# Who makes the high part of the scaled inputs in the first layer's experts

**Profile.** How to read it: one execution, slowest core, us unless ns; L and a number is a source line. 1 busy time by engine, 2 the same in 40 slices (tenths; PEclk the granted TensorE clock), 3 DMA queues, 4 the chain that set the end, 5 groups by cost and what they waited for, 6 DMA issues and landing times. The chain is left out here.

```text
span 2765.9 us, 52487 instructions
## 1 busy us (share of the span) xinstructions
PE 2392.1 (86%) x18157; PEld 2116.1 (77%) x18157; DVE 1702.3 (62%) x3875; ACT 1162.9 (42%) x2307; POOL 1390.2 (50%) x1255
## 2 busy tenths in 40 slices
PE   3399999997088885999999999746999999999999
PEld 2278888887088884777878778645999999999998
DVE  6477777776366773666666666435555555555555
ACT  1055555554066662555555555422333333333333
POOL 2444454543556674677777776522343333333433
PEclk9699999996599997999999999857999999999999
DMA  3355554541255453222222222220000000000001
GB/s 100 107 116 118 115 121 111 117 100 78 97 197 187 175 178 93 62 68 73 63 68 64 67 72 59 52 70 23 18 13 15 17 11 17 17 11 17 17 11 48
DMA packets 142805, 205.11 MB, mean 74 GB/s; under 512 B 43236, under 2 KB 123948, under 8 KB 137004
## 3 DMA queue, kind: packets, MB, share of 16 engines
q1 hardware_dynamic: 123116, 167.00, 22.0%
q0 software_dynamic: 19520, 35.91, 4.6%
HBM read 109.76 MB, written 26.87 MB: 49 GB/s over the span
## 5 line engine op out<-in xcount | busy, mean ns | idle before, releaser
L1969 POOL TENSOR_TENSOR e_hid_s<-e_hid,e_hid_s 128x512 fp32r<-128x512 f32 (+1 forms) x231 | 271.5, 1175 | 537.7 <-ACT e_hid_s L2029 537.7
L865 POOL TENSOR_SCALAR a_prob<-a_prob,a_row_inv 100x361 f32<-100x361 f32 x256 | 310.2, 1213 | 180.1 <-DVE a_row_inv L913 175.4
L1998 DVE TENSOR_TENSOR e_hid<-e_sg,e_ps_u 128x512 f32<-128x512 f32 (+1 forms) x231 | 145.6, 630 | 385.8 <-ACT e_sg L2022 320.7
L61 PE MATMUL e_ps_g<-all_x_s,e_w_s 128*128 128x512 f32 (+1 forms) x1386 | 325.5, 370 | 31.0 <-POOL e_w_s L1961 31.0
L1982 DVE SCALAR_TENSOR_TENSOR all_acc<-e_ps_d,e_wt,all_acc 128x256 f32<-128x256 f32 x825 | 343.0, 475 | 1.2 <-PE e_ps_d L61 1.2
L61 PEld LDWEIGHTS e_ps_d<-e_w_s,e_hid_s 128*128 128x128 f32 x2475 | 325.3, 190 | 12.2 <-POOL e_hid_s L1969 2.0
L61 PE MATMUL e_ps_d<-e_w_s,e_hid_s 128*128 128x256 f32 x2475 | 332.6, 282 | 1.4 <-POOL e_hid_s L1969 1.4
L61 PE MATMUL e_ps_u<-all_x_s,e_w_s 128*128 128x512 f32 (+1 forms) x1386 | 321.0, 367 | 0.0
L436 DVE TENSOR_REDUCE a_neg_max<-a_ps_e 100x1 f32<-100x361 f32 x512 | 248.0, 526 | 71.8 <-PE a_ps_e L619 70.9
L61 PEld LDWEIGHTS e_ps_g<-all_x_s,e_w_s 128*128 128x128 f32 x1386 | 241.2, 190 | 54.4 <-POOL e_w_s L1961 31.1
L61 PEld LDWEIGHTS e_ps_u<-all_x_s,e_w_s 128*128 128x128 f32 x1386 | 253.9, 188 | 31.8
(11 more groups left out here) (220 smaller groups left out, 4530.4 us busy)
## 6 DMA issues: line engine op xcount, KB each, us to landing
w_w<-in_w SPq DMA_DIRECT2D x40, 1024.0 KB, 6.9
a_ks<-a_kl SPq DMA_DIRECT2D x256, 90.5 KB
a_ks<-a_kt_s SPq DMA_DIRECT2D x256, 90.2 KB, 3.0
e_w<-in_we SPq DMA_DIRECT2D x33, 384.0 KB, 3.0
a_ctx<-in_ctx POOLq DMA_DIRECT2D x32, 361.0 KB, 3.5
a_ks<-a_kt_s POOLq DMA_DIRECT2D x128, 90.2 KB, 2.9
a_ctx<-in_ctx SPq DMA_DIRECT2D x32, 361.0 KB, 3.3
a_qs<-q_parts SPq DMA_DIRECT2D x96, 100.0 KB, 4.1
```

Source lines behind the costliest of these rows:

```text
L61: ins = nc.tensor.matmul(out, x, y, start=first and n == 0, stop=last and n == len(parts) - 1)
L865: nc.gpsimd.tensor_scalar(prob[n % 6][:, 0:NK], prob[n % 6][:, 0:NK], row_inv[:, b % 2, h:h + 1], None, ALU.mult).then_inc(n_ready, 1)
L1969: nc.gpsimd.tensor_tensor(hid_s[q][1][:, 0:cols], hid[q][:, 0:cols], hid_s[q][0][:, 0:cols].bitcast(F32), ALU.subtract).then_inc(hid_low, 1)
L1998: nc.vector.tensor_tensor(hid[q][:, 0:cols], sg[q][:, 0:cols], ps_u[q][:, 0:cols], ALU.mult).then_inc(hid_ready, 1)
```

**Starting point.**

| what | value |
|---|---|
| median of 3 runs | 2761.9 us |
| the profiled execution | 2767.59 us, its span 2765.9 us |
| stage of the first layer's experts | about 761 to 1056 us of the span |
| 770 to 1050 us: TensorE, waiting for h_s before the first product | 37.2 us in 17 waits, 2.7 at most |
| 770 to 1050 us: GpSimd, waiting for y before the store | 84.8 us in 19 waits |
| 770 to 1050 us: ScalarE, waiting for the second product before the weights' casts | 72.9 us in 18 waits |
| the cast of h_t on VectorE (L1634), 20 times | shortest 426 ns, median 6103, longest 6190 |
| the low parts of the hidden values on VectorE (L1645), 40 times | shortest 1211 ns, median 1218, longest 4965 |
| first run of four subtractions of GpSimd (775.67 us) | 10.17 us; a cast of VectorE in it 0.92 us, the subtraction behind it 2.78 us |
| the later runs of four | about 9.4 us each |
| one tile of TensorE without waits | 5.95 + 0.60 + 5.93 us (first product, transposes, second product) |
| start of one run of GpSimd to the next | 907.92 to 922.68 us: 14.76 us |

**Reference program.**

```python
eid = jnp.argmax(feats @ centroids.T, axis=1)
xhat = (feats - mu) * jax.lax.rsqrt(var + EPS)
for e in range(E):                      # 8 experts, 256 -> 1024 -> 256
    mask = (eid == e).astype(feats.dtype)[:, None]
    h = xhat * gamma[e] + beta[e]
    y = feats + jax.nn.relu(h @ w1[e] + b1[e]) @ w2[e] + b2[e]
    alpha = jax.nn.sigmoid(feats @ centroids[e])[:, None]
    out = out + mask * (alpha * y + (1.0 - alpha) * feats)
```

**Modification.** ScalarE makes the high part of the scaled inputs (h_s, part 0), between its ReLU operations of the second half of a tile and its cast of that half. VectorE keeps the scaling and the low part. Its order in a step becomes: low part of the first half of the hidden values of j+1, scaling of j+2, low part of the scaled inputs of j+2, low part of the second half of the hidden values of j+1, result of j. The semaphores are split to match (scaled, h_high, h_ready).

```diff
--- before.py
+++ after.py
@@ -1542,8 +1542,8 @@
         ps_t = [m.ps(f"ps_t{j}") for j in two]
         ps_u = [m.ps(f"ps_u{j}") for j in range(4)]
         ps_y = [m.ps(f"ps_y{j}") for j in range(H2)]
-        (t_done, h_ready, u_done, hid_ready, hid_high, hid_low, y_done, y_ready) = (
-            m.sem(n) for n in ("t_done", "h_ready", "u_done", "hid_ready", "hid_high", "hid_low",
+        (t_done, scaled, h_high, h_ready, u_done, hid_ready, hid_high, hid_low, y_done, y_ready) = (
+            m.sem(n) for n in ("t_done", "scaled", "h_high", "h_ready", "u_done", "hid_ready", "hid_high", "hid_low",
                                "y_done", "y_ready"))
         xs_loaded = [m.sem(f"xs_loaded{j}") for j in two]
         b2_loaded = m.sem("b2_loaded")
@@ -1622,34 +1622,37 @@
 
                 dve.wait_ge(t_done, j + 1)
                 if later(j, 1):
-                    dve.wait_ge(h_ready, j * 3)
+                    dve.wait_ge(h_ready, j)
+                    dve.wait_ge(h_high, j)
                 if later(j, 2):
                     dve.wait_ge(u_done, (j - 1) * 4)
                 for c in range(DC):
                     ins = nc.vector.tensor_scalar(h_t[:, c, :], ps_t[p][:, c * SLOT_TILE:(c + 1) * SLOT_TILE],
                                                   affine[p][:, FC + c:FC + c + 1],
                                                   affine[p][:, FC + DC + c:FC + DC + c + 1], ALU.mult, ALU.add)
-                ins.then_inc(h_ready, 1)
-                dve.wait_ge(h_ready, j * 3 + 1)
-                nc.vector.tensor_copy(h_s[p][0][:, :, :], h_t[:, :, :]).then_inc(h_ready, 1)
-                dve.wait_ge(h_ready, j * 3 + 2)
+                ins.then_inc(scaled, 1)
+
+            def h_low_part(j, p):
+                dve.wait_ge(h_high, j + 1)
                 nc.vector.tensor_tensor(h_s[p][1][:, :, :], h_t[:, :, :], h_s[p][0][:, :, :].bitcast(F32),
                                         ALU.subtract).then_inc(h_ready, 1)
 
-            def hid_low_parts(j, p):
-                if later(j, 2):
+            def hid_low_part(j, p, i):
+                if i == 0 and later(j, 2):
                     dve.wait_ge(y_done, (j - 1) * H2)
-                for i in two:
-                    dve.wait_ge(hid_high, j * 2 + i + 1)
-                    of_i = slice(i * FC // 2, (i + 1) * FC // 2)
-                    nc.vector.tensor_tensor(hid_s[p][1][:, of_i, :], hid[p][:, of_i, :],
-                                            hid_s[p][0][:, of_i, :].bitcast(F32), ALU.subtract).then_inc(hid_low, 1)
+                dve.wait_ge(hid_high, j * 2 + i + 1)
+                of_i = slice(i * FC // 2, (i + 1) * FC // 2)
+                nc.vector.tensor_tensor(hid_s[p][1][:, of_i, :], hid[p][:, of_i, :],
+                                        hid_s[p][0][:, of_i, :].bitcast(F32), ALU.subtract).then_inc(hid_low, 1)
 
             def tile(j, half, p):
+                if exists(j + 1):
+                    hid_low_part(j + 1, 1 - p, 0)
                 if exists(j + 2):
                     scale_in(j + 2, p)
+                    h_low_part(j + 2, p)
                 if exists(j + 1):
-                    hid_low_parts(j + 1, 1 - p)
+                    hid_low_part(j + 1, 1 - p, 1)
                 if later(j, 2):
                     dve.wait_ge(stored[p], half * 16)
                 dve.wait_ge(b2_loaded, (j + 1) * 16)
@@ -1657,8 +1660,11 @@
                     dve.wait_ge(y_done, j * H2 + s + 1)
                     nc.vector.tensor_tensor(y[p][:, s, :], ps_y[s][:, 0:D], b2[p][:, :], ALU.add).then_inc(y_ready, 1)
             scale_in(0, 0)
+            h_low_part(0, 0)
             scale_in(1, 1)
-            hid_low_parts(0, 0)
+            h_low_part(1, 1)
+            for i in two:
+                hid_low_part(0, 0, i)
             peeled(nc.vector, N_ST, tile)
 
         @block.scalar
@@ -1671,7 +1677,13 @@
                     act.wait_ge(*((u_done, (j - 1) * 4), (y_done, (j - 1) * H2))[which])
                 weights.high_parts(weight, parts)
 
-            def relu(j, p):
+            def h_high_part(j, p):
+                act.wait_ge(scaled, j + 1)
+                if later(j, 2):
+                    act.wait_ge(u_done, (j - 1) * 4)
+                nc.scalar.copy(h_s[p][0][:, :, :], h_t[:, :, :]).then_inc(h_high, 1)
+
+            def relu(j, p, h_next):
 
                 if later(j, 2):
                     act.wait_ge(hid_low, (j - 1) * 2)
@@ -1682,6 +1694,8 @@
                         o = fc % UG * SLOT_TILE
                         nc.scalar.activation(hid[p][:, fc, :], ps_u[fc // UG][:, o:o + SLOT_TILE], ACT.Relu,
                                              bias=affine[p][:, fc:fc + 1]).then_inc(hid_ready, 1)
+                    if i and h_next is not None:
+                        h_high_part(h_next, 1 - p)
                     act.wait_ge(hid_ready, j * FC + (i + 1) * FC // 2)
                     of_i = slice(i * FC // 2, (i + 1) * FC // 2)
                     nc.scalar.copy(hid_s[p][0][:, of_i, :], hid[p][:, of_i, :]).then_inc(hid_high, 1)
@@ -1692,8 +1706,10 @@
                 if exists(j + 2):
                     split(j + 2, half + 1, p, 0)
                 if exists(j + 1):
-                    relu(j + 1, 1 - p)
-            relu(0, 0)
+                    relu(j + 1, 1 - p, j + 2 if exists(j + 2) else None)
+            h_high_part(0, 0)
+            h_high_part(1, 1)
+            relu(0, 0, None)
             peeled(nc.scalar, N_ST, tile)
 
         @block.tensor
@@ -1701,7 +1717,7 @@
             def transposes(j, half, p):
                 pe.wait_ge(xs_loaded[p], half * 32 + 32)
                 if later(j, 2):
-                    pe.wait_ge(h_ready, (j - 1) * 3)
+                    pe.wait_ge(scaled, j - 1)
                 for c in range(DC):
                     for s in range(H2):
                         o = c * SLOT_TILE + s * P
@@ -1709,7 +1725,7 @@
                 ins.then_inc(t_done, 1)
 
             def up(j, p):
-                pe.wait_ge(h_ready, j * 3 + 3)
+                pe.wait_ge(h_ready, j + 1)
                 pe.wait_ge(w_low, j * 4 + 2)
                 for g in range(4):
                     if later(j, 1):
```

**After the run.** Slower: a run takes 0.97% more time than it did.

The kernel now takes 2786.38 us (median of four runs, 2785.35 to 2794.18) against 2761.66 us (2759.94 to 2762.02) of the kernel before. It is slower by the ratio 1.0097, 95% interval 1.0078 to 1.0116. The profiled execution took 2785.7 us, its span is 2784.0 us.

A forecast was written before the change was run, and what follows sets the result against it. A loop of GpSimd and VectorE was taken to bound the stage. Behind GpSimd's run, 5.0 plus about 0.25 us against 3.34 gave 1.9 us more for some 17 tiles, 33 us: 2795 us, range 2768 to 2810.

The forecast's parts named there:

- What bounds the stage: First layer's experts: a loop of GpSimd and VectorE sets the pace, 14.76 us a tile, not TensorE or VectorE's arithmetic.
- The wait is not the cast's own: VectorE: with the cast gone, the low part of the first hidden half stands still until GpSimd is done.
- The new order is what makes the kernel slower: VectorE's order: the scaling queues behind the waiting low part, ScalarE's two casts behind the scaling; 1.9 us more a tile.
- The size: Whole kernel: 1.9 us more for each of some 17 tiles, 33 us in all, giving 2795 us.
- the new stretch behind GpSimd's run: After GpSimd's last subtraction: first half 1.2, scaling 0.99, ScalarE's casts 0.55 and 1.05, second half 1.2; sum 5.0 us.
- The handovers: Behind GpSimd's run: more handovers between engines add about 0.25 us a tile.
- The blocked half: VectorE's low part of the first hidden half, counted as 1.2 us behind GpSimd's last subtraction.
- The old stretch: Before the change, behind GpSimd's last subtraction: cast's rest 0.3, low part 0.69, two halves 2.35; sum 3.34 us.
- The way to the other side: VectorE let in between GpSimd's subtractions, TensorE paces at 12.5 us a tile, near 2724 us; faster by over 0.2%: chance 0.19.

**Why the time came out as predicted.**

**What bounds the stage: right.** The prediction said that a loop of GpSimd and VectorE paces the stage: GpSimd subtracts the weights' high parts four times, VectorE stands still meanwhile, then makes its low parts and the result, and GpSimd starts again only after that result. In four kernels (before, the change, and each half of the change alone) GpSimd's run stays at 9.4 us, and the stretch behind it moves with the time: 5.37 us before, 6.94 with the change, 6.41 with the new order alone, 4.91 with the cast on ScalarE alone, for 14.76, 16.34, 15.81 and 14.31 us a tile, and 2761.66 (2763.47 beside the experiments), 2786.38, 2784.47 and 2751.73 us in all. TensorE does not pace it: without waits its tile took 12.5 us before, and with the change it stood 53.5 us waiting for the scaled inputs. After one such wait, idle from 909.12 to 913.37 us, its granted clock was 0.50 (1.2 GHz) from 913.4 to 917 us, and the first product took 8.65 us in place of 5.96. Yet the period was still 16.35 us (916.70 to 933.05).

**The wait is not the cast's own: right.** The prediction said that taking the cast from VectorE would not remove its wait, since a subtraction of two SBUF operands stands still as well. With the change the first subtraction in VectorE's order started at 903.39 us and ended at 910.85, 1.09 us behind GpSimd's run. A probe took one of its operands from PSUM (a constant zero, so the true low part is left out; the transposes had to share one PSUM buffer), with VectorE's order and GpSimd's work unchanged. There the subtraction took 1.22 us in all 20 tiles and the kernel 2737.9 us. The Trainium skill, page "SBUF — State Buffer", section "Who interferes with whom", says that a VectorE instruction with two SBUF inputs contends with a GpSimd instruction that reads SBUF, and that one with at most one SBUF input, outside the two-port modes, does not. For the subtraction the traces agree with both halves: up to 7.53 us with two inputs, 1.22 us with one. The cast that was moved has one SBUF input and stood still too, up to 6.19 us before; it would have to fall under the exception for two-port modes, which no run here shows.

**The new order is what makes the kernel slower: right, and shown by taking the change apart.** The main cause of the slower time is that the blocked subtraction now stands first in VectorE's order, with the scaling and ScalarE's casts queued behind it, as the prediction had it. With ScalarE's cast kept and VectorE's first order put back, the kernel took 2751.73 us, 35 us less than with the change and 12 us less than before (2763.47). With the new order alone and the cast on VectorE it took 2784.47 us, a loss of 21.0 us where the whole change lost 24.7. The move of the cast is worth 0.45 us a tile under the first order (14.76 to 14.31) and costs about 0.53 us under the new one (15.81 to 16.34). Under the new order the cast stands in the serial stretch behind GpSimd's run, and ScalarE holds back the cast of the second hidden half until the scaling is done.

**The size: too large by a third.** The prediction set 1.9 us more a tile for some 17 tiles, 33 us, hence 2795 us. Seventeen periods it was (786.13 to 1063.83 us, 277.70 us in all, against 251.08 before), but 1.57 us each, 26.6 us; the whole kernel lost 24.7 us. The term that was mis-sized is the new stretch behind GpSimd's run up to the end of the second half: 5.0 us of operations plus 0.25 for handovers, 5.25 us, where the trace has 4.85 (909.76 to 914.61). The handovers cost nothing net: ScalarE's second cast starts at 912.32 us while the record of its first ends at 912.42, and from the end of the scaling at 911.76 to the start of the next cast it is 0.04 us. The blocked half ended 1.09 us behind the run, not 1.2. The old stretch was 3.29 us, against 3.34 predicted.

**The way to the other side: did not come about, but is real in one run.** The prediction named as the strongest rival that VectorE is let in between GpSimd's subtractions, near 2724 us. At 903.39 us it was not, though two boundaries of GpSimd's run of four, each operation about 2.35 us long, lay within its wait. Only in the first run, which is stretched to 10.47 us, was it let in. Had the blocked operation not waited, the time would indeed have gone that way: with the one PSUM operand it fell to 2737.9 us, though there the next subtraction of two SBUF operands still waited for GpSimd (4.60 us for 0.69 of work).

**What to carry to other kernels.**

Where GpSimd works in long runs, look in the trace for VectorE operations that take far longer during these runs than elsewhere. Here they were the subtractions of two SBUF operands and the cast from SBUF to SBUF; the scaling, which reads PSUM, was not held up (0.99 us during a run). In VectorE's order, put what is not held up ahead of what is, so that it runs during GpSimd's time. An operation that shows 6 us where it once shows 0.4 is waiting, and moving it to another engine can hand the wait to the next operation that is held up in the same way. Before such a move, ask what stands behind that next one.

**What the runs showed of the hardware beyond the expected.**

A blocked VectorE operation was not let in at the boundaries of GpSimd's back-to-back subtractions: in the changed kernel it waited from 903.39 to 910.85 us past those at about 905.1 and 907.4 us (900.36 plus two and three times 2.35). In the first run of four of the same kernel it was:

```profile
772.17 10.47 POOL L1258 TENSOR_TENSOR w_w_s<-w_w,w_w_s 128x1024 fp32r<-128x1024 f32 x4 [23.48 <-ACT w_w_s L1252]
...
777.51 2.92 DVE L1645 TENSOR_TENSOR e_hid_s<-e_hid,e_hid_s 128x1024 fp32r<-128x1024 f32 x1 [5.12 <-ACT e_hid_s L1701]
```

The third boundary is estimated at 779.22 us (772.17 plus three times 2.35). With 1.22 us of work from there the subtraction would end at 780.44, and it ended at 780.43. GpSimd's run was about 1.07 us longer than the later ones. What differs between the first run and the later ones was not tried and stays open.

Successive records of one engine overlap by about 0.1 us (a VectorE subtraction at 913.39 with 1.22 us ends at 914.61, the next operation starts at 914.54), so a chain that is summed from operation lengths comes out slightly long.
